# Down products of the expert stages in fp32 on uncut operands

**Trace summary.** One profiled execution on the slowest core, in us unless ns is written; L12 is line 12 of the kernel. 1 busy time (PEld: TensorE's weight loads), 2 busy tenths in 40 slices (PEclk: granted clock), 3 DMA queues, 4 the chain that ended last, 5 costly groups with the idle time before them and its releaser, 6 DMA issues. The chain is left out here.

```text
span 1760.4 us, 22917 instructions
## 1 busy us (share of the span) xinstructions
PE 1428.9 (81%) x8400; PEld 1023.4 (58%) x8400; DVE 1118.1 (64%) x2196; ACT 633.4 (36%) x1172; POOL 328.4 (19%) x256
## 2 busy tenths in 40 slices
PE   4899999588999667999768999885799777058996
PEld 3556555377888556888633444333578644046885
DVE  6555444387775567788375556734577658975766
ACT  1354444253333123333215555661433223013331
POOL 1110000163333002433221311000132300001223
PEclk9799878589999888999868999995899888568998
DMA  7622500220000000000032202001000000000000
GB/s 150 87 38 38 73 2 8 74 66 1 1 1 1 0 1 1 1 1 1 31 45 46 46 1 46 2 1 72 1 1 0 0 0 0 1 0 1 1 24 24
DMA packets 20968, 38.97 MB, mean 22 GB/s; under 512 B 4432, under 2 KB 6224, under 8 KB 20360
## 3 DMA queue, kind: packets, MB, share of 16 engines
q1 hardware_dynamic: 20872, 37.70, 11.2%
HBM read 14.54 MB, written 2.10 MB: 9 GB/s over the span
## 5 line engine op out<-in xcount | busy, mean ns | idle before, releaser
L1611 DVE TENSOR_REDUCE attn_negm<-ps 128x2 f32<-128x1024 f32 (+3 forms) x256 | 256.2, 1021 | 118.8 <-PE ps L1250 60.3
L1460 ACT ACTIVATE attn_probs<-ps 128x512 f32<-128x512 f32 (+3 forms) x512 | 237.1, 515 | 206.8 <-PE ps L1273 125.4
L787 POOL TENSOR_TENSOR moe_h_low<-moe_h,moe_h_high 128x512 fp32r<-128x512 f32 x96 | 138.0, 1439 | 327.6 <-ACT moe_h_high L737 327.6
L1264 PE MATMUL ps<-attn_qs,attn_ks 49*128 49x512 f32 (+4 forms) x512 | 159.7, 437 | 37.2 <-ACT attn_probs L1460 34.8
L1240 PE MATMUL ps<-attn_ks,attn_qs 48*128 48x512 f32 (+4 forms) x512 | 124.2, 482 | 21.7 <-DMA attn_ks<-attn_part_low 17.0
L754 ACT ACTIVATE moe_silu<-ps 128x512 f32<-128x512 f32 x96 | 57.4, 598 | 228.6 <-PE ps L660 228.5
L1264 PEld LDWEIGHTS ps<-attn_qs,attn_ks 51*128 51x128 f32 (+1 forms) x512 | 75.5, 203 | 103.7 <-ACT attn_probs L1460 94.8
L1288 PE MATMUL ps<-attn_probs,attn_va 128*32 128x512 f32 (+3 forms) x1024 | 133.5, 599 | 0.0
L1240 PEld LDWEIGHTS ps<-attn_ks,attn_qs 50*128 50x128 f32 (+1 forms) x512 | 53.6, 206 | 90.6 <-issue 60.0
L423 POOL TENSOR_TENSOR mlp1m_kept_low<-mlp1m_h,mlp1m_kept_high 128x512 fp32r<-128x512 f32 x32 | 43.4, 1388 | 304.0 <-ACT mlp1m_kept_high L393 304.0
L810 DVE TENSOR_TENSOR moe_h<-moe_silu,ps 128x512 f32<-128x512 f32 x64 | 43.5, 687 | 56.9 <-PE ps L667 39.3
(11 more groups left out here) (336 smaller groups left out, 3728.9 us busy)
## 6 DMA issues: line engine op xcount, KB each, us to landing
attn_qs<-attn_part_high SPq DMA_DIRECT2D x64, 128.0 KB, 4.8
attn_qs<-attn_part_low SPq DMA_DIRECT2D x32, 128.0 KB, 4.5
attn_ks<-attn_part_high SPq DMA_DIRECT2D x32, 128.0 KB, 5.7
attn_ks<-attn_part_low SPq DMA_DIRECT2D x16, 128.0 KB, 6.9
out_x<-x SPq DMA_DIRECT2D x4, 512.0 KB, 2.6
x<-in_x SPq DMA_DIRECT2D x1, 1536.0 KB, 9.9
attn_qs<-attn_mT SPq DMA_DIRECT2D x64, 4.0 KB
moe_raw<-in_f_gate SPq DMA_DIRECT2D x2, 512.0 KB, 6.2
```

Source lines behind the costliest of these rows:

```text
L787: pool.tensor_tensor(hc.low[:, j % RING, :], h[:, j % RING, :], hc.high[:, j % RING, :], ALU.subtract).then_inc(low_done, 1)
L1264: last = pe.matmul(ps[:, SC + k, 0:width2(kt)], ks[e:e + ROWS2, b % 2, key_tile(hd), kt * P:(kt + 1) * P], qs[e:e + ROWS2, b % 2, hd // 2, ...
L1460: act.activation(pr[:, s2 % RING, j, 0:n], ps[:, SC + k, 0:n], ACT.Exp, scale=HD ** -0.5).then_inc(exp_done, 1)
L1611: dve.tensor_reduce(m, ps[:, 2 * half:2 * half + 2, 0:width1(qt)], AX, ALU.max, negate=True).then_inc(r1_free, 1)
```

**Old kernel.**

| what | value |
|---|---|
| median of 3 executions | 1751.46 us (1744.29 to 1766.39) |
| profiled execution, its own time | 1762.21 us |
| its span | 1760.4 us |
| mean granted TensorE clock | 0.874 |
| busy: TensorE, VectorE, ScalarE, GpSimd | 1428.9, 1118.1, 633.4, 328.4 us |

**Task.**

```python
queries = (hidden_states @ W_q).reshape(2, n, RETRIEVAL // 2)
routing = jnp.einsum('tnd,tdk->tnk', queries, keys)
scores2, idx2 = jax.lax.top_k(routing, TOP_K)
...
scores, pk = jax.lax.top_k(all_scores, TOP_K)
indices = jnp.take_along_axis(all_idx, pk, axis=-1)
de = down_embed[indices]
ue = up_embed[indices]
ew = jnp.einsum('nh,nkh->nk', x, de)
ew = jax.nn.silu(ew) * jax.nn.softmax(scores, axis=-1)
experts_states = jnp.einsum('nk,nkh->nh', ew, ue).reshape(b, s, h)
mlp = jax.nn.silu(x @ gate_w) * (x @ up_w) @ down_w
return mlp.reshape(b, s, h) + experts_states
```

**Patch.** The down products, and the experts' up products that are made by the same function, become one fp32 matmul on uncut `h` and uncut weights in place of three fp32r matmuls on parts. `w_down` and `w_ue` are loaded straight into their place, with no cutting, so the cut pieces fall from nine to six. ScalarE's high part and GpSimd's low part of `h` are gone with their buffers; TensorE waits for VectorE's product, and VectorE's ring buffer is freed by the down product. GpSimd keeps the cutting of the other weights and the normalising of the later images. The other products stay in parts.

```diff
--- before.py
+++ after.py
@@ -541,11 +541,10 @@
         nb = [NormBuffers(Scope(nc, f"{name}_norm{i}", stack), 2 * NT) for i in range(2)]
         minus = s.sb("minus", [P, 2 * NT])
         H = INTER // 2
-        left, right, first, second, both = slice(0, H), slice(H, INTER), slice(0, FC // 2), slice(FC // 2, FC), slice(None)
+        left, right, both = slice(0, H), slice(H, INTER), slice(None)
         parts = [] if sources is None else [
             ("wq", wq, (both, both, both)), ("gate", w_gate, (both, both, left)), ("up", w_up, (both, both, left)),
-            ("down", w_down, (both, first, both)), ("gate", w_gate, (both, both, right)), ("up", w_up, (both, both, right)),
-            ("down", w_down, (both, second, both)), ("de", w_de, (both, both, both)), ("ue", w_ue, (both, both, both))]
+            ("gate", w_gate, (both, both, right)), ("up", w_up, (both, both, right)), ("de", w_de, (both, both, both))]
         raw = {}
 
         def place_raw(ks):
@@ -555,7 +554,7 @@
                     key, halves, at = parts[k]
                     raw[k] = Scope(nc, name, short).sb(f"raw{k}", halves.high[at].shape)
 
-        N_H, N_WTS = 4, 7
+        N_H, N_WTS = 3, 5
         if parts:
             place_raw(range(N_WTS, len(parts)))
         xn = s.sb("xn", [P, 2, NT, D])
@@ -565,7 +564,6 @@
         if parts:
             place_raw(range(N_H))
         h = s.sb("h", [P, RING, T])
-        hc = Halves(s.sb("h_high", [P, RING, T], F32R), s.sb("h_low", [P, RING, T], F32R))
         sx, sy = s.sb("sx", [P, U, NKEYS]), s.sb("sy", [P, U, NKEYS])
         tx, ty, ts = s.sb("tx", [P, U, K8]), s.sb("ty", [P, U, K8]), s.sb("ts", [P, U, K8])
         ix, iy = s.sb("ix", [P, U, K8], U32), s.sb("iy", [P, U, K8], U32)
@@ -586,7 +584,6 @@
         iota, rankw = g["iota"], g["rankw"]
         gate_ready, up_ready = s.sem("gate_ready"), s.sem("up_ready")
         silu_done, prod_done = s.sem("silu_done"), s.sem("prod_done")
-        high_done, low_done = s.sem("high_done"), s.sem("low_done")
         down_done, x_done = s.sem("down_done"), s.sem("x_done")
         arg_ready, exp_done, w_ready = s.sem("arg_ready"), s.sem("exp_done"), s.sem("w_ready")
         route_steps, norm_steps, stats_ready = s.sem("route_steps"), s.sem("norm_steps"), s.sem("stats_ready")
@@ -594,9 +591,10 @@
         q_ready, qt_ready, r_ready, r_free = s.sem("q_ready"), s.sem("qt_ready"), s.sem("r_ready"), s.sem("r_free")
         LO, HI = slice(0, LOWKEYS), slice(LOWKEYS, LOWKEYS + NKEYS)
         PR = slice(LOWKEYS + NKEYS, LOWKEYS + NKEYS + K8 * K8)
-        CUTS_BEFORE_ROWS, CUTS_BEFORE_CHUNKS = 3, 6
+        CUTS_BEFORE_ROWS, CUTS_BEFORE_CHUNKS = 3, 5
         part_in = [s.sem(f"part{k}_in") for k in range(len(parts))]
         w_high, w_low = s.sem("w_high"), s.sem("w_low")
+        plain_in = {n: s.sem(n + "_in") for n in ("down", "ue")} if parts else {}
         block = stack.enter_context(nc.Block())
 
         @block.sync
@@ -605,6 +603,10 @@
                 if k == N_WTS:
                     sp.wait_ge(transposed, 2)
                 sp.dma_start(raw[k][:], sources[key][at]).then_inc(part_in[k], 16)
+                if k == 2:
+                    sp.dma_start(w_down[:], sources["down"]).then_inc(plain_in["down"], 16)
+            for key in ("ue",) if parts else ():
+                sp.dma_start(w_ue[:], sources[key]).then_inc(plain_in[key], 16)
             for dst, src, sem in load_later:
                 sp.dma_start(dst, src).then_inc(sem, 16)
 
@@ -678,17 +680,13 @@
                 if j == 0:
                     pe.wait_ge(r_free, [2, 3, 4, 4][b])
                     at_least(pe, x_done, b - 1)
-                if b == 0 and j in (0, FC // 2):
-                    weights("down", j > 0)
-                if b == 0 and j == FC:
-                    weights("ue")
-                pe.wait_ge(low_done, NCH * b + j + 1)
+                if parts and b == 0 and j in (0, FC):
+                    pe.wait_ge(plain_in["down" if j == 0 else "ue"], 16)
+                pe.wait_ge(prod_done, NCH * b + j + 1)
                 down_w, jw = (w_down, j) if j < FC else (w_ue, j - FC)
                 for t in range(NT):
-                    for k, (hp, wp) in enumerate(products(hc, down_w)):
-                        last = pe.matmul(ps[:, bank + t // 2, (t % 2) * D:(t % 2 + 1) * D], hp[:, j % RING, t * P:(t + 1) * P],
-                                         wp[:, jw, :], start=j == 0 and t % 2 == 0 and k == 0,
-                                         stop=j == NCH - 1 and k == 2, skip_group_check=True)
+                    last = pe.matmul(ps[:, bank + t // 2, (t % 2) * D:(t % 2 + 1) * D], h[:, j % RING, t * P:(t + 1) * P],
+                                     down_w[:, jw, :], start=j == 0 and t % 2 == 0, stop=j == NCH - 1, skip_group_check=True)
                 last.then_inc(down_done, 1)
 
             for step in (rows, queries, router):
@@ -731,11 +729,6 @@
                 act.activation(scores[:, NT * ROWS[k]:NT * ROWS[k] + NT, :],
                                ps[:, ROW_BANK[k] + 1, :].rearrange("p (t k) -> p t k", t=NT), ACT.Copy).then_inc(r_free, 1)
 
-            def high_part(n):
-                act.wait_ge(prod_done, n + 1)
-                at_least(act, down_done, n - RING + 1)
-                act.activation(hc.high[:, n % RING, :], h[:, n % RING, :], ACT.Copy).then_inc(high_done, 1)
-
             for k in range(CUTS_BEFORE_ROWS):
                 cut(k)
             for k in range(2):
@@ -752,12 +745,10 @@
                     act.wait_ge(gate_ready, n + 1)
                     at_least(act, prod_done, n - 1)
                     act.activation(sg[:, j % 2, :], ps[:, 2 * (j % 2), :], ACT.Silu).then_inc(silu_done, 1)
-                    if n >= 1:
-                        high_part(n - 1)
                     if j == (4 if b == 0 else 0):
                         act.wait_ge(arg_ready, b + 1)
                         act.activation(ex[:, :, :], arg[:, :, :], ACT.Exp).then_inc(exp_done, 1)
-                    if b == 0 and j < 3:
+                    if b == 0 and j < 1:
                         cut(CUTS_BEFORE_CHUNKS + j)
                     if b < 2 and j == 6:
                         high_row(2 + b)
@@ -765,7 +756,6 @@
                         copy_queries(2 + b)
                     if b < 2 and j == 8:
                         copy_scores(2 + b)
-            high_part(CHUNKS - 1)
 
         @block.gpsimd
         def _(pool):
@@ -780,17 +770,11 @@
             for k, (key, halves, at) in enumerate(parts):
                 pool.wait_ge(w_high, k + 1)
                 pool.tensor_tensor(halves.low[at], raw[k][:], halves.high[at], ALU.subtract).then_inc(w_low, 1)
-            for b in range(B):
-                for j in range(NCH):
-                    n = NCH * b + j
-                    pool.wait_ge(high_done, n + 1)
-                    pool.tensor_tensor(hc.low[:, j % RING, :], h[:, j % RING, :], hc.high[:, j % RING, :],
-                                       ALU.subtract).then_inc(low_done, 1)
-                    if b < 2 and j == 1:
-                        pool.wait_ge(stats_ready, 1)
-                        at_least(pool, w_low, len(parts))
-                        pool.wait_ge(transposed, 1 + b)
-                        normalise(2 + b)
+            for b in range(2):
+                pool.wait_ge(stats_ready, 1)
+                at_least(pool, w_low, len(parts))
+                pool.wait_ge(transposed, 1 + b)
+                normalise(2 + b)
 
         @block.vector
         def _(dve):
@@ -805,7 +789,7 @@
                 n = NCH * b + j
                 dve.wait_ge(silu_done, n + 1)
                 dve.wait_ge(up_ready, n + 1)
-                at_least(dve, low_done, n - RING + 1)
+                at_least(dve, down_done, n - RING + 1)
                 if j < FC:
                     dve.tensor_tensor(h[:, j % RING, :], sg[:, j % 2, :], ps[:, 2 * (j % 2) + 1, :],
                                       ALU.mult).then_inc(prod_done, 1)
@@ -2010,6 +1994,11 @@
         sb, loads = {}, {}
         sb.update(place([*common, "f0_kb"], stack))
 
+        def place_experts(into):
+
+            cut = place_halves([n for n in ["f0_wq", *ffn0] if n not in ("f0_down", "f0_ue")], into)
+            return {**cut, **place(["f0_down", "f0_ue"], into)}
+
         def place_halves(names, into):
 
             return {n: Halves(*(into.enter_context(nc.sbuf_tensor(f"{n}_{part}", list(a[n].shape), F32R))
@@ -2043,7 +2032,7 @@
                       loading(["iota", "rankw", "f0_kb"], "router"))
         sb.update(place(att1, stack))
         early = stack.enter_context(ExitStack())
-        halves = place_halves(["f0_wq", *ffn0], early)
+        halves = place_experts(early)
         experts = dict({n[3:]: w for n, w in halves.items()}, kb=sb["f0_kb"])
         expert_feed_forward(nc, "moe0", g, experts, {n[3:]: a[n] for n in halves}, loading(att1, "att1"))
         feature_attention(nc, "feat", g)
```

**Forecast.** The prediction took TensorE to bound the expert stages: 50 us from cheaper down products plus 6 from dropped cutting, less 10 for waits on VectorE, made 46 us off, 1705 us, between 1688 and 1727.

**Outcome.** Slower: a run takes 0.68% more time than it did.

The changed kernel takes 1767.46 us in the median (1759.37 to 1780.53) against 1752.36 us before (1744.29 to 1766.39): ratio 1.0068, 95% interval 1.0041 to 1.0096. The forecast was 46 us faster.

What follows compares the result with a forecast made beforehand.

Steps and rivals of the forecast that it cites:

- the price of one fp32 product: Down products: one fp32 matmul costs TensorE 0.22 us a tile, read from the scan stage, against 0.35 us for three cut matmuls.
- The term of -50 us: Both expert stages: each of 384 tiles gets 0.13 us cheaper on TensorE, about 50 us, nearly all on the path.
- The path: Body of the expert stages: TensorE sets the pace, busy 50.00 of 50 us at a granted clock of 1.00.
- The cutting's share: Start of the first stage and each end: no weight cutting ahead of products, no way through high and low part; 6 us off.
- The give-back for VectorE: Expert stages: VectorE, 3.3 us of a 3.66 us chunk with bursts of routing, makes TensorE wait for some products; 10 us back.
- the forecast price: Down products in the expert stages: 0.22 us of TensorE time for a tile's one fp32 matmul.
- The rival way to a slower kernel: Down products: fp32 matmuls do not overlap, clock 0.90, 0.42 us a tile; adds 27 us, 1778 us; slower by over 2%: 0.04.

**Why the prediction was wrong.**

**The main cause.** The prediction was 1705 us, 46 us faster; the change measured 12 us slower, because one fp32 product of 128 rows by 256 columns costs TensorE 0.43 us where three fp32r matmuls cost 0.35. With nothing changed but that product, and all cutting kept, the kernel took 1784.38 us against 1753.95, 33 us slower (ratio 1.0188).

**The step that failed: the price of one fp32 product.** The prediction divided the busy time of a like group in the scan stage, 28.3 us, by the 128 in its row and got 0.22 us. But that row counts records, the instructions in the profile, and an fp32 product leaves two. The scan's loop makes 4 images x 4 tiles x 4 products = 64 on that line, so the price was 28.3 / 64 = 0.44 us, and the kernel and the row of before had both numbers. After the change the row of the edited line says 512 and 256 records where the program has 256 and 128 products, starts 0.216 us apart. The term of -50 us (0.13 us off 384 tiles) was +30 us (0.08 us on each); the product put in alone measured +33.

The Trainium skill, in "FP8 and Floating Point Precision" under "TensorE Precision Notes", counts four passes through the array for true fp32. The trace agrees in size: 0.43 us against 0.117 us for one fp32r matmul of the same shape is 3.7 times, spread over two records.

**The path was read rightly.** TensorE sets the pace in the body of the expert stages before and after (50.00 busy of 50 us at a clock of 1.00 in both). That is why the price came through in full: 0.31 us on a chunk of 4.19, and 4.0 and 3.5 us on the second and third image.

**The cutting's share was too small.** The prediction took 6 us off for the dropped cutting. With three fp32r matmuls a tile kept (on uncut `h` and a stand-in for the weights) and the cutting gone, the kernel took 1738.72 us against 1753.95 (ratio 0.9927), 13 us faster. In the first image of the first stage TensorE had waited 4.0 us for GpSimd's first low part, which stood behind the cutting of the last weights, and 1.9 us for a product; from 374 to 390 us its granted clock was 0.89, and after the change 1.00. That image ends 9 us earlier, although its down products cost more. The dropped cutting is what brought the loss from some 30 us to 12.

**The give-back for VectorE was taken from the wrong load.** The prediction gave back 10 us because VectorE, at 39.63 of 50 us, would be nine tenths full at the shorter chunk. That load belongs to the kernel with GpSimd at work beside it, work that the prediction counted at nothing in the body because nobody waited for it. With two fp32r matmuls a tile (0.235 us, near the forecast price) and the cutting kept, TensorE waited for VectorE's products and the kernel took 1740.54 us, 14 us faster than before where 45 had been saved on TensorE. With the cutting gone too, VectorE's load is 33.24 of 50 us, TensorE no longer waited for `h`, and the kernel took 1706.16 us, 47 us faster. So at the forecast price the change would have come out near the forecast, and the price turned its sign. That nearness is partly luck: 45 us for the price and 13 for the cutting make 58, of which some 11 did not arrive. No run shows where they stay, and they are hardly more than the noise of the two ratios (8 and 5 us to either side).

**The rival way to a slower kernel named another cause.** It had each fp32 matmul fail to overlap and cost its listed 0.379 us, with the clock down to 0.90, 0.42 us in all. The records do overlap (0.216 us apart), there are two of them, and the clock in the body stayed at 1.00. That its 0.42 us lies next to the measured 0.43 is luck.

**What to carry to other kernels.**

Before you price a new instruction from a group of the profile, divide the group's time by the products that the program makes, and compare that count with the records in the row; where they differ, one product is several records. An fp32 product is worth about four fp32r ones here, so in this kernel three matmuls on parts beat one fp32 matmul where TensorE sets the pace, even with the cutting. And an engine's load read before a change holds after it only if what runs beside it stays.

**What the runs showed of the hardware beyond that.**

Some of VectorE's steps get longer while GpSimd works. One step on 128 x 8 numbers in the start of the first stage took 2.32 us before, when GpSimd was cutting a weight, and 0.17 us after, when it was not. Before:

```profile
361.94 2.39 POOL L782 TENSOR_TENSOR f_up_low<-moe_raw,f_up_high 128x1024 fp32r<-128x1024 f32 x1
...
362.04 2.32 DVE L514 TENSOR_SCALAR moe_norm_half<-moe_norm_var 128x8 int32<-128x8 int32 x1
```

After:

```profile
362.00 0.17 DVE L514 TENSOR_SCALAR moe_norm_half<-moe_norm_var 128x8 int32<-128x8 int32 x1
```

The Trainium skill, in "SBUF — State Buffer" under "Who interferes with whom", says that a VectorE instruction in a two-port mode, which `tensor_scalar` can enter when its operands allow it, uses a port pair that it shares with GpSimd: whichever of the two issues first has the pair for its whole instruction, and the other is blocked. The rows agree: GpSimd began first, and VectorE's step ended at 364.36 us, 0.03 us after GpSimd's. The same section says that a VectorE instruction with two inputs in SBUF contends with a GpSimd instruction that reads SBUF. A step of this kind on 128 x 2048 numbers took 2.28 us alone and 3.38 us when a GpSimd low part was under way as it began, all in one kernel (two fp32r matmuls a tile, cutting kept).

Over an image this adds up. On the third image of the first stage, 46.5 us long in both kernels, VectorE is busy for 36.20 us before and for 30.75 us with three fp32r matmuls and the cutting gone, in 79 instructions each.
